# Delta heads: zeroed blocks by transfer, attention products per half, key activation after the gates

## The chip, the cores and the metric

The kernel runs on one core of a Trainium2 chip. The metric is the device time of one execution in microseconds (us). A change of the time is the median of several runs of the changed kernel against the median of runs of the kernel before.

## What is computed

The reference is a decoder of two layers on x (4 sequences of 256 tokens, 256 features, fp32). The change touches its first block alone, a gated delta rule with 16 key heads and 32 value heads of 128 features, worked in chunks. Cut to what matters (h is a head, the chunk is 64 tokens in the reference and 128 in the kernel):

```
y = silu(causal_conv4(x @ W_qkvz))            # q, k, v of every head; z is the gate
M    = strict_lower(k_b @ k.T * decay)
Tinv = inverse(eye + M)
u, w = Tinv @ v_b, Tinv @ (k_b * exp(g))
attn = lower(q @ k.T * decay)
for each chunk:
    v_new = u - w @ S
    o     = (q * exp(g)) @ S + attn @ v_new
    S     = S * exp(g_last) + kdecay.T @ v_new
out = rmsnorm(o * silu(z)) @ W_out
```

Behind it come a context mixing, routed experts, a latent attention, a cross attention and a gated MLP, which the change leaves alone.

## The kernel before, in words

Every engine (TensorE PE, VectorE DVE, ScalarE ACT, GpSimd POOL, and SP, which issues the transfers) has its own instruction list, written out by hand; semaphores alone order them. The function delta_heads runs 16 steps, one for each key head, and each step handles the two value heads that share the key (VR = 2) in two chunks (NC = 2): four groups g, each with a tile of 128 x 512 that holds four units of 128 x 128, one for each sequence b. The helper loop writes steps 0, 1, 14 and 15 out and loops over the pairs between. While head h is worked, the front of head h+1 (projection, convolution, activation, norms) is made alongside it.

A step in the order of TensorE's list (lines 674 to 739):

- KK and KQ: products of keys with keys and queries. VectorE masks them into KKm and KQm; VectorE multiplies E (the decays) with KKm into **M** (L1017), GpSimd multiplies E with KQm into **at** (L1138).
- Six of the eight front products of the next head (L585); ScalarE unpacks them (L753), VectorE convolves them (L877 to L881). The output of the head before follows (end, L619 and L631), which waits for GpSimd's output factor (L1127), then the last two front products.
- fill_z: the gate projection z (L609), four uses of a ring of two PSUM banks; ScalarE's gate (L766) empties each bank.
- The inverse. M is cut into 16 x 16 diagonal blocks and the rest. The diagonal blocks go through DRAM so that they come to lie one on each partition: SP stores them in eight transfers (L545), loads them as prob (L547), VectorE inverts them by substitution in 15 steps, each a multiplication (L1036) and a reduction (L1038) that waits for it, SP stores the inverse (L549) and loads it back in eight transfers into the diagonal blocks of **TdT** (L552), whose other elements were set to zero once. The rest is **C**, M with the diagonal blocks zeroed, which GpSimd makes by a multiplication with a mask (L1143). TensorE forms the products LT and L of C and TdT and then L2T (L640); ScalarE empties them (L782).
- F_SS: sums of squares of the next head's keys and queries by 32 products with a column of ones (L593), from GpSimd's squares (L1104), which are kept in the tiles of M once M is stored and C is made. norms and GpSimd's norm_pow follow.
- solve(0): four rounds of products into two PSUM banks y (L647), each copied by ScalarE (L786, y_copy), to X. Then the attention products O (L640, KX with at), the state S0 (KX with kd), KS and QS, solve(1), the second pair of attention products, and F_KT of the next head (L598).

ScalarE's silu (L761) finishes the four convolved tiles of the next head; silu 0 is the keys, 1 the queries. GpSimd's square j waits for silu j. ScalarE's list runs in order: unpack 6 and 7, silu 0, four gates, the copies of LT, L and L2T with silu 1 and 2 between the pairs, solve(0), silu 3, and so on; ahead of the head's end come the decays (Exp, L813). The table of activation functions is loaded twice a head.

The work ring has four PSUM banks (w), the front ring two (f), y two.

Of the kernel before, what the change touches and what calls it, by code (L numbers as in the profile page):

```python
# [14 lines left out]
ALU = mybir.AluOpType  # L15
# [3 lines left out]
P = 128  # L19
B, T, DIM = 4, 256, 256  # L20
# [133 lines left out]
def constants(nc, K):  # L154

    with ExitStack() as ctx:
        t = Tools(nc, ctx, "c_")
        made, loaded = t.sem("made"), t.sem("loaded")
        block = ctx.enter_context(nc.Block())

        @block.sync
        def _(sp):
            for c in range(NC):
                sp.dma_start(K["xs"][:, c * B:(c + 1) * B, :],
                             K["x_dram"].rearrange("b (c p) d -> c p b d", p=P)[c]).then_inc(loaded, 16)
            sp.wait_ge(loaded, 16 * NC)

        @block.gpsimd
        def _(pool):
            n = 0  # L170
            for name in ("ident", "ones", "upper", "strict_lower", "off_blocks"):
                pool.memset(K[name][:, :], 0.0 if name == "ident" else 1.0).then_inc(made, 1)
                n += 1
            pool.memset(K["minus_half"][:, :], -0.5).then_inc(made, 1)
            pool.wait_ge(made, n + 1)

            pool.affine_select(out=K["ident"][:, :], in_=K["ident"][:, :], compare_op=ALU.not_equal, fill=1.0,
                               base=0, pattern=[[-1, P]], channel_multiplier=1)

            pool.affine_select(out=K["upper"][:, :], in_=K["upper"][:, :], compare_op=ALU.is_ge, fill=0.0,  # L180
                               base=0, pattern=[[1, P]], channel_multiplier=-1)

            pool.affine_select(out=K["strict_lower"][:, :], in_=K["strict_lower"][:, :], compare_op=ALU.is_gt,
                               fill=0.0, base=0, pattern=[[-1, P]], channel_multiplier=1)

            v = K["off_blocks"][:, :].rearrange("p (b j) -> p b j", j=16)
            pool.affine_select(out=v, in_=v, compare_op=ALU.is_ge, fill=0.0, base=-16,
                               pattern=[[-16, P // 16], [0, 16]], channel_multiplier=1).then_inc(made, 1)
            pool.wait_ge(made, n + 2)
# [59 lines left out]
HK, HV, DK = 16, 32, 128  # L249
VR = HV // HK  # L250
TAPS = 4
SUB = 16
# [120 lines left out]
def delta_heads(nc, K):  # L373
# [34 lines left out]
    with ExitStack() as ctx:  # L408
# [30 lines left out]
        M = [M_all[:, g, :] for g in range(NG)]  # L439
        C = [t.sb(f"C{g}", [P, B * P]) for g in range(NG)]  # L440
        KX = [t.sb(f"KX{j}", [P, B * P]) for j in range(4)]
# [14 lines left out]
        first_order = ogT[0:VR]  # L456
        sq = [M[0:2], M[2:4]]
        to_sub = K["scr_d"]
# [8 lines left out]
         g_loaded, e_raw, e_abs,  # L467
         e_ready, m_ready, at_ready, c_ready, d_stored, d_loaded, sub_done, t_stored, t_loaded,
         u_ready, u_sq, f_part, f_pow, f_ready, uf_ready, dve_sem, taps_in, dve_first, x_ready) = (
            t.sem(s) for s in (  # L470
                "setup", "w_loaded", "wz_loaded", "f_mul", "wo_loaded", "conv_done", "silu_done", "sq_done",
                "rn_ready",
                "sc_ready", "g_loaded", "e_raw", "e_abs", "e_ready", "m_ready", "at_ready", "c_ready", "d_stored",
                "d_loaded", "sub_done", "t_stored", "t_loaded", "u_ready", "u_sq", "f_part", "f_pow",
# [4 lines left out]
        block_of = lambda a, k: a[:, :, :].rearrange("p g (b t) -> p (g b) t", b=B)[  # L479
            SUB * k:SUB * (k + 1), :, SUB * k:SUB * (k + 1)]  # L480
        tokens4 = lambda a, c, b: a[:, b * T + c * P:b * T + (c + 1) * P]
        over = lambda mask: broadcast(mask[:, :], 1, B)
# [28 lines left out]
        def _(sp):  # L511
# [25 lines left out]
            def body(s, more, prev):  # L537
# [8 lines left out]
                sp.wait_ge(d_stored, s.count(16 * NSUB, 16 * NSUB))  # L546
                sp.dma_start(prob[:, :, :], to_sub.rearrange("u k i j -> (u k) i j")).then_inc(d_loaded, 16)  # L547
                sp.wait_ge(sub_done, s.count(1, 1))
                sp.dma_start(from_sub.rearrange("u k i j -> (u k) i j"), inv[:, :, :]).then_inc(t_stored, 16)  # L549
# [14 lines left out]
            sp.wait_ge(d_stored, 16 * NSUB * HK)  # L564
            sp.wait_ge(t_stored, 16 * HK)

        @block.tensor
        def _(pe):
# [105 lines left out]
            def body(s, more, prev):  # L674
# [23 lines left out]
                pe.wait_ge(t_loaded, s.count(16 * NSUB, 16 * NSUB))  # L698
                pe.wait_ge(c_ready, s.count(NG, NG))
                for pair in range(2):  # L700
                    gs = (2 * pair, 2 * pair + 1)
                    for g in gs:
                        four(s, names["LT", g], lambda b: unit(C[g], b), lambda b: unit(TdT[g], b))
                        four(s, names["L", g], lambda b: unit(TdT[g], b), lambda b: unit(C[g], b))
                    for g in gs:
                        work.wait_emptied(pe, s, names["LT", g])
                        work.wait_emptied(pe, s, names["L", g])
                        four(s, names["L2T", g], lambda b: unit(nL[g % 2], b), lambda b: unit(nLT[g], b))
# [4 lines left out]

                solve(s, 0)
                for a in range(VR):
                    pe.wait_ge(y_read[a], s.count(Y_USES, 5))
                pe.wait_ge(at_ready, s.count(NG, NG))
                for a in range(VR):
                    four(s, O_USE[a], lambda b: unit(at[a], b), lambda b: unit(X[a], b))
# [14 lines left out]
                for a in range(VR):  # L734
                    pe.wait_ge(y_read[a], s.count(Y_USES, 9))
                for a in range(VR):
                    four(s, O_USE[2 + a], lambda b: unit(at[2 + a], b), lambda b: unit(X[a], b))
# [6 lines left out]
        def _(act):  # L744
# [76 lines left out]
            def body(s, more, prev):  # L821
# [9 lines left out]
                if more:  # L831
                    for f in range(6, 8):
                        unpack(nxt, f)
                    silu(nxt, 0)
                for k in range(4):
                    gate(s, more, k)
                for pair in range(2):
                    gs = (2 * pair, 2 * pair + 1)
# [259 lines left out]
        def _(pool):  # L1098
# [31 lines left out]
            def body(s, more, prev):  # L1130
# [8 lines left out]
                if prev:  # L1139
                    output_factor(prev, 1)  # L1140
                for g in range(NG):
                    pool.wait_ge(m_ready, s.count(NG, g + 1))
                    pool.tensor_tensor(tile4(C[g]), tile4(M[g]), over(K["off_blocks"]), ALU.mult).then_inc(c_ready, 1)  # L1143
                if more:
                    pool.wait_ge(d_stored, s.count(16 * NSUB, 16 * NSUB))
                    pool.wait_ge(c_ready, s.count(NG, NG))
                    square(nxt, 0)
                    square(nxt, 1)
                    norm_pow(nxt)
# [1463 lines left out]
def program(nc, dram, out, stages=range(6)):  # L2613
    K = dict(dram)
    with ExitStack() as ctx:
        keep = Tools(nc, ctx, "k_")
        K["xs"] = keep.sb("xs", [P, NT, DIM])
        K["xnT"] = keep.sb("xnT", [P, KC, TOK])
        for name in ("ident", "ones", "upper", "strict_lower", "off_blocks"):
            K[name] = keep.sb(name, [P, P])  # L2620
# [81 lines left out]
```

## Time and profile before

| what | value |
|---|---|
| median of three runs | 2440.23 us (2440.04 to 2440.66) |
| the profiled execution | 2439.5 us |
| its span, first to last instruction | 2437.7 us |
| TensorE busy | 2159.3 us, 89% |
| VectorE busy | 1516.2 us, 62% |
| ScalarE busy | 1211.6 us, 50% |
| GpSimd busy | 650.5 us, 27% |
| mean granted clock of TensorE | 0.900 of full speed |

The profile is one execution recorded by the hardware. Times in its timelines are microseconds from the start of the span. PE is TensorE's matmul, PEld its weight load, SPq the issue of transfers. A line such as L640 names the line of the kernel; where a helper issues an instruction it is the helper's line, so L640 stands for all products that the helper four makes, and the tiles tell them apart. Tiles of one kind share a name: d_KX holds KKm, KQm, X and Y, d_w the four work banks. What stands in square brackets is the time that the engine stood idle before the instruction, and what ended it.

### The profile page before, as it was taken

The numbers are of one execution on the slowest core, as the hardware profiler recorded it, in microseconds if no ns is written. First come the engines' busy times: TensorE is split into PE (matmuls) and PEld (weight loads), VectorE is DVE, ScalarE is ACT, GpSimd is POOL, SyncE is SP. The second block draws the span as 40 slices with busy tenths as digits, with TensorE's granted clock in tenths as the row PEclk, the third lists the DMA queues.
The fourth block names the chain that finished last, engine by engine and source line by source line (L and its number), as shares of the span: only waits on it lengthen the run. The fifth ranks groups of instructions, "written<-read, shape, count | busy, mean of one in ns | idle before, by whom it ended". The sixth has DMA issues, their size and how long they took to land. (4 is left out here: it accounts for less than half of the span.)

```text
span 2437.7 us, 37330 instructions
## 1 busy us (share of the span) xinstructions
PE 2159.3 (89%) x13108; PEld 1734.5 (71%) x13108; DVE 1516.2 (62%) x2701; ACT 1211.6 (50%) x2713; POOL 650.5 (27%) x396
## 2 busy tenths in 40 slices
PE   4799999999999999999999886699969998699977
PEld 2588778778777877877877885488856665366646
DVE  6756865866785686686678523655456665644443
ACT  4365556565566565656556543233325554344332
POOL 0333442442343244243234401000023332200010
PEclk8799999999999999999999897799989999755569
DMA  3111101201210110120120000211000101430010
GB/s 107 47 25 57 44 23 58 61 8 55 61 44 24 57 44 24 57 61 9 55 61 18 5 10 11 61 50 49 15 24 26 26 26 37 124 84 1 1 39 18
DMA packets 148383, 98.16 MB, mean 40 GB/s; under 512 B 85924, under 2 KB 123814, under 8 KB 148200
## 3 DMA queue, kind: packets, MB, share of 16 engines
q1 hardware_dynamic: 148200, 95.81, 14.1%
q8 instruction: 104, 1.70, 0.3%
q14 instruction: 79, 0.65, 0.1%
HBM read 84.10 MB, written 11.67 MB: 39 GB/s over the span
## 5 line engine op out<-in xcount | busy, mean ns | idle before, releaser
L753 ACT ACTIVATE d_padded<-d_f 64x256 f32<-64x256 f32 x512 | 194.3, 379 | 231.7 <-PE d_f L585 220.9
L786 ACT ACTIVATE d_KX<-d_y 128x512 f32<-128x512 f32 x256 | 152.9, 597 | 150.5 <-PE d_y L647 150.5
L1120 POOL TENSOR_TENSOR d_fb<-d_fb,k_minus_half 128x8 f32<-128x8 f32 x32 | 53.7, 1679 | 523.9 <-DVE d_fb L979 523.9
L2323 DVE TENSOR_REDUCE y_nmax<-y_s 128x4 f32<-128x1024 f32 x64 | 78.3, 1225 | 109.7 <-PE y_s L2134 109.7
L609 PE MATMUL d_f<-a_w_z,k_xnT 128*128 128x256 f32 x512 | 120.6, 390 | 17.4 <-ACT d_z L766 12.8
L609 PEld LDWEIGHTS d_f<-a_w_z,k_xnT 128*128 128x128 f32 x512 | 96.4, 193 | 47.8 <-ACT d_z L766 18.4
L1138 POOL TENSOR_TENSOR d_at<-d_E,d_KX 128x512 f32<-128x512 f32 x64 | 121.7, 1932 | 4.9 <-DVE d_KX L1006 4.9
L1036 DVE TENSOR_TENSOR d_prod<-d_inv,d_prob 128x1 f32<-128x1 f32 (+14 forms) x240 | 112.4, 468 | 12.5 <-DMA d_prob<-scr_d 4.8
L631 PE MATMUL d_w<-d_w_out,d_ogT 128*128 128x256 f32 x512 | 116.7, 387 | 0.6
L585 PE MATMUL d_f<-a_w_v,d_quarters 128*128 128x512 f32 x256 | 116.9, 600 | 0.0
L1057 DVE TENSOR_TENSOR d_nLT<-d_w,d_z 128x512 f32<-128x512 f32 x32 | 22.1, 692 | 148.0 <-PE d_w L640 147.6
L631 PEld LDWEIGHTS d_w<-d_w_out,d_ogT 128*128 128x128 f32 x512 | 98.1, 194 | 15.7 <-issue 2.5
L1079 DVE TENSOR_TENSOR d_nLT<-d_w,d_nL 128x512 f32<-128x512 f32 x32 | 22.0, 688 | 129.5 <-PE d_w L640 129.5
L1104 POOL TENSOR_TENSOR d_M<-d_kT 128x512 f32<-128x512 f32 x32 | 48.3, 1530 | 189.0 <-ACT d_kT L761 189.0
L1127 POOL TENSOR_TENSOR d_L2T<-d_nLT,d_fo 128x512 f32<-128x512 f32 x64 | 92.7, 1469 | 5.8 <-DVE d_fo L984 5.8
L1143 POOL TENSOR_TENSOR d_C<-d_M,k_off_blocks 128x512 f32<-128x512 f32 x64 | 93.1, 1481 | 2.5 <-DVE d_M L1017 2.5
L879 DVE SCALAR_TENSOR_TENSOR d_vT<-d_padded,d_tap,d_vT 128x1024 f32<-128x1024 f32 x64 | 92.1, 1440 | 2.3
L585 PEld LDWEIGHTS d_f<-a_w_v,d_quarters 128*128 128x128 f32 x256 | 45.7, 189 | 61.7 <-issue 37.3
L1104 POOL TENSOR_TENSOR d_M<-d_qT 128x512 f32<-128x512 f32 x32 | 50.2, 1589 | 146.9 <-ACT d_qT L761 146.9
L805 ACT ACTIVATE d_junk<-d_nLT 128x128 f32<-128x128 f32 x256 | 79.0, 309 | 13.7 <-DVE d_nLT L1082 5.2
L640 PE MATMUL d_w<-d_TdT,d_C 128*128 128x128 f32 x512 | 71.0, 283 | 16.5 <-DMA d_TdT<-scr_t 16.5
L640 PE MATMUL d_w<-d_KX,d_at 128*128 128x128 f32 x512 | 64.7, 280 | 23.5 <-issue 23.5
(432 smaller groups left out, 6013.9 us busy)
## 6 DMA issues: line engine op xcount, KB each, us to landing
d_g_row<-g_rows SPq DMA_DIRECT2D x32, 512.0 KB, 4.6
a_w_k<-W_qkvz SPq DMA_DIRECT2D x16, 512.0 KB, 5.1
a_w_q<-W_qkvz SPq DMA_DIRECT2D x16, 512.0 KB, 6.0
a_w_v<-W_qkvz SPq DMA_DIRECT2D x16, 512.0 KB, 7.0
a_w_z<-W_qkvz SPq DMA_DIRECT2D x16, 256.0 KB, 3.3
d_w_out<-W_out SPq DMA_DIRECT2D x16, 256.0 KB, 2.9
f_w<-W1T SPq DMA_DIRECT2D x22, 128.0 KB, 2.2
f_w<-W3T SPq DMA_DIRECT2D x22, 128.0 KB, 2.3
```

Of the source, the lines that this page charges most:

```text
L585: last = pe.matmul(bank[:, :], own, w_in[min(j, 2)][:, k, :], start=(k == 0), stop=(k == KC - 1))
L609: last = pe.matmul(front.bank(s, f)[:, i * 256:(i + 1) * 256], xnT[:, k, columns(2 * j + i)], w_in[3][:, k, :], start=(k == 0), stop=(k == ...
L631: last = pe.matmul(work.bank(s, base + YO + j)[:, i * 256:(i + 1) * 256], unit(ogT[2 * c + a], b), w_out[:, a, :], start=(a == 0), stop=(a ...
L640: last = pe.matmul(unit(work.bank(s, u), b), lhsT(b), rhs(b), start=True, stop=True)
L753: last = act.activation(padded[j % NCB][64 * half:64 * (half + 1), 2 * (f % 2) + i, TAPS - 1:], front.bank(s, f)[64 * i:64 * (i + 1), half ...
L786: act.activation(out[:, :], ybank[a][:, :], ACT.Copy).then_inc(y_read[a], 1)
L879: link(dve.scalar_tensor_tensor(out=y, in0=src[:, :, k:k + T], scalar=w[:, j, k:k + 1], in1=y, op0=ALU.mult, op1=ALU.add))
L1036: ch.link(dve.tensor_tensor(prod[:, 0:i, 0:i], inv[:, 0:i, 0:i], broadcast(prob[:, i, 0:i], 1, i), ALU.mult))
L1104: pool.tensor_tensor(sq[j][half][:, :], v, v, ALU.mult).then_inc(sq_done, 1)
L1127: pool.tensor_tensor(tile4(ufac[g]), tile4(usil[g]), col4(fo[:, g % 2, :], g // 2), ALU.mult).then_inc(uf_ready, 1)
L1138: pool.tensor_tensor(at[g][:, :], E[g][:, :], KQm[c][:, :], ALU.mult).then_inc(at_ready, 1)
L1143: pool.tensor_tensor(tile4(C[g]), tile4(M[g]), over(K["off_blocks"]), ALU.mult).then_inc(c_ready, 1)
```

## The change

1. The mask off_blocks and the tiles C are gone. M itself is used in the place of C: once the eight stores of the diagonal blocks have landed and the load of prob is issued, SP issues eight transfers that copy a block of zeros of TdT (partitions 0 to 15, columns 16 to 31 of each unit, never written after the start) over the diagonal blocks of M. TensorE waits for their semaphore, m_cleared, where it waited for c_ready. GpSimd's squares of the next head get tiles of their own (squared, in the space of C) and no longer wait for the stores and for C.
2. The attention products wait per half: the first four for the first value head's copy, the next four for the second's, in both chunks. The wait for at moves ahead of them.
3. ScalarE's activation of the next head's keys (silu 0) moves behind the four gates.

```diff
@@ constants
-            for name in ("ident", "ones", "upper", "strict_lower", "off_blocks"):
+            for name in ("ident", "ones", "upper", "strict_lower"):
...
-            v = K["off_blocks"][:, :].rearrange("p (b j) -> p b j", j=16)
-            pool.affine_select(out=v, in_=v, compare_op=ALU.is_ge, fill=0.0, base=-16,
-                               pattern=[[-16, P // 16], [0, 16]], channel_multiplier=1).then_inc(made, 1)
@@ delta_heads, tiles
-        C = [t.sb(f"C{g}", [P, B * P]) for g in range(NG)]
+        squared = [t.sb(f"squared{g}", [P, B * P]) for g in range(NG)]
-        sq = [M[0:2], M[2:4]]
+        sq = [squared[0:2], squared[2:4]]
+        zero_block = TdT_all[:, :, :].rearrange("p g (b t) -> p (g b) t", b=B)[0:SUB, :, SUB:2 * SUB]
@@ SP, body
                 sp.dma_start(prob[:, :, :], to_sub.rearrange("u k i j -> (u k) i j")).then_inc(d_loaded, 16)
+                for k in range(NSUB):
+                    sp.dma_start(block_of(M_all, k), zero_block).then_inc(m_cleared, 16)
                 sp.wait_ge(sub_done, s.count(1, 1))
@@ TensorE, body
-                pe.wait_ge(c_ready, s.count(NG, NG))
+                pe.wait_ge(m_cleared, s.count(16 * NSUB, 16 * NSUB))
...
-                        four(s, names["LT", g], lambda b: unit(C[g], b), lambda b: unit(TdT[g], b))
-                        four(s, names["L", g], lambda b: unit(TdT[g], b), lambda b: unit(C[g], b))
+                        four(s, names["LT", g], lambda b: unit(M[g], b), lambda b: unit(TdT[g], b))
+                        four(s, names["L", g], lambda b: unit(TdT[g], b), lambda b: unit(M[g], b))
...
                 solve(s, 0)
+                pe.wait_ge(at_ready, s.count(NG, NG))
                 for a in range(VR):
                     pe.wait_ge(y_read[a], s.count(Y_USES, 5))
-                pe.wait_ge(at_ready, s.count(NG, NG))
-                for a in range(VR):
                     four(s, O_USE[a], lambda b: unit(at[a], b), lambda b: unit(X[a], b))
...
                 solve(s, 1)
                 for a in range(VR):
                     pe.wait_ge(y_read[a], s.count(Y_USES, 9))
-                for a in range(VR):
                     four(s, O_USE[2 + a], lambda b: unit(at[2 + a], b), lambda b: unit(X[a], b))
@@ ScalarE, body
                     for f in range(6, 8):
                         unpack(nxt, f)
-                    silu(nxt, 0)
                 for k in range(4):
                     gate(s, more, k)
+                if more:
+                    silu(nxt, 0)
@@ GpSimd, body
-                for g in range(NG):
-                    pool.wait_ge(m_ready, s.count(NG, g + 1))
-                    pool.tensor_tensor(tile4(C[g]), tile4(M[g]), over(K["off_blocks"]), ALU.mult).then_inc(c_ready, 1)
                 if more:
-                    pool.wait_ge(d_stored, s.count(16 * NSUB, 16 * NSUB))
-                    pool.wait_ge(c_ready, s.count(NG, NG))
                     square(nxt, 0)
                     square(nxt, 1)
```

## Rows read from the trace of the kernel before

**Rows 1.** The head of the profile's page.

```profile
span 2437.7 us, 37330 instructions
```

**Rows 2.** TensorE's waits, 36 to 1470 us: total us, times, longest us.

```profile
PE d_w L640 <- DMA d_TdT<-scr_t: 16.5, 16, 5.6
PE d_f L609 <- ACT d_z L766: 12.8, 14, 0.9
```

**Rows 3.** Groups by line, 36 to 1470 us: busy us, mean ns | idle before, releaser.

```profile
L640 PE MATMUL d_w<-d_KX,d_L2T 128*128 128x128 f32 x512 | 71.4, 298 | 0.0
L640 PE MATMUL d_w<-d_KX,d_at 128*128 128x128 f32 x512 | 64.7, 280 | 23.5 <-issue 23.5
```

**Rows 4.** Timeline of TensorE in one steady head: start, us, instruction [idle before].

```profile
542.62 3.72 PE L609 MATMUL d_f<-a_w_z,k_xnT 128*128 128x256 f32 x16
547.25 3.72 PE L609 MATMUL d_f<-a_w_z,k_xnT 128*128 128x256 f32 x16 [0.91 <-ACT d_z L766]
551.38 1.16 PE L640 MATMUL d_w<-d_TdT,d_C 128*128 128x128 f32 x8 [0.41 <-DMA d_TdT<-scr_t]
...
562.36 3.63 PE L593 MATMUL d_f<-k_ones,d_M 128*128 128x1 f32 x32
```

**Rows 5.** Timeline of ScalarE, the same head.

```profile
544.22 1.28 ACT L761 ACT_TABLE_LOAD   x1
545.52 1.06 ACT L761 ACTIVATE d_kT<-d_kT 128x1024 f32<-128x1024 f32 x1
546.60 1.08 ACT L766 ACTIVATE d_z<-d_f 128x512 f32<-128x512 f32 x2
...
557.62 1.05 ACT L761 ACTIVATE d_qT<-d_qT 128x1024 f32<-128x1024 f32 x1
```

**Rows 6.** Timeline of VectorE, the same head: first, fourth and fifth multiplication.

```profile
532.28 1.22 DVE L1036 TENSOR_TENSOR d_prod<-d_inv,d_prob 128x1 f32<-128x1 f32 x1
...
536.21 1.00 DVE L1036 TENSOR_TENSOR d_prod<-d_inv,d_prob 128x16 f32<-128x16 f32 x1
...
537.45 0.19 DVE L1036 TENSOR_TENSOR d_prod<-d_inv,d_prob 128x25 f32<-128x25 f32 x1
```

**Rows 7.** Timeline of GpSimd, the same head: the masks and the query squares.

```profile
531.24 5.93 POOL L1143 TENSOR_TENSOR d_C<-d_M,k_off_blocks 128x512 f32<-128x512 f32 x4
...
558.74 3.22 POOL L1104 TENSOR_TENSOR d_M<-d_qT 128x512 f32<-128x512 f32 x2 [8.67 <-ACT d_qT L761]
```

**Rows 8.** Timeline of SP's issues, the same head.

```profile
522.01 3.77 SPq L545 DMA_DIRECT2D scr_d<-d_M  x8
527.03 0.34 SPq L547 DMA_DIRECT2D d_prob<-scr_d  x1
544.18 0.34 SPq L549 DMA_DIRECT2D scr_t<-d_inv  x1
```

**Rows 9.** Timelines of the first head; its last row is M of a steady head.

```profile
116.00 2.08 PE L640 MATMUL d_w<-d_TdT,d_C 128*128 128x128 f32 x8 [5.60 <-DMA d_TdT<-scr_t]
...
81.31 10.99 DVE L1017 SCALAR_TENSOR_TENSOR d_M<-d_E,d_s,d_KX 128x128 f32<-128x128 f32 x16
...
86.20 1.31 POOL L1143 TENSOR_TENSOR d_C<-d_M,k_off_blocks 128x512 f32<-128x512 f32 x1 [0.23 <-DVE d_M L1017]
...
92.38 1.28 POOL L1143 TENSOR_TENSOR d_C<-d_M,k_off_blocks 128x512 f32<-128x512 f32 x1 [0.75 <-DVE d_M L1017]
...
517.70 4.29 DVE L1017 SCALAR_TENSOR_TENSOR d_M<-d_E,d_s,d_KX 128x128 f32<-128x128 f32 x16
```

**Rows 10.** Timelines of the last head: first and third slow multiplication, triangular products.

```profile
1397.22 0.94 DVE L1036 TENSOR_TENSOR d_prod<-d_inv,d_prob 128x1 f32<-128x1 f32 x1 [4.80 <-DMA d_prob<-scr_d]
...
1399.61 1.00 DVE L1036 TENSOR_TENSOR d_prod<-d_inv,d_prob 128x9 f32<-128x9 f32 x1
...
1415.38 1.32 PE L640 MATMUL d_w<-d_TdT,d_C 128*128 128x128 f32 x8 [3.50 <-DMA d_TdT<-scr_t]
```

**Rows 11.** Groups by line, 36 to 1470 us: the first products of each solve.

```profile
L647 PE MATMUL d_y<-d_vpp,d_TdT 128*128 128x128 f32 x512 | 84.0, 333 | 0.7 <-issue 0.7
```

More of the change, by code:

```diff
@@ L183, in _ @@
             pool.affine_select(out=K["strict_lower"][:, :], in_=K["strict_lower"][:, :], compare_op=ALU.is_gt,
-                               fill=0.0, base=0, pattern=[[-1, P]], channel_multiplier=1)
-            v = K["off_blocks"][:, :].rearrange("p (b j) -> p b j", j=16)
-            pool.affine_select(out=v, in_=v, compare_op=ALU.is_ge, fill=0.0, base=-16,
-                               pattern=[[-16, P // 16], [0, 16]], channel_multiplier=1).then_inc(made, 1)
+                               fill=0.0, base=0, pattern=[[-1, P]], channel_multiplier=1).then_inc(made, 1)
             pool.wait_ge(made, n + 2)
@@ L467, in delta_heads @@
          g_loaded, e_raw, e_abs,
-         e_ready, m_ready, at_ready, c_ready, d_stored, d_loaded, sub_done, t_stored, t_loaded,
+         e_ready, m_ready, at_ready, m_cleared, d_stored, d_loaded, sub_done, t_stored, t_loaded,
          u_ready, u_sq, f_part, f_pow, f_ready, uf_ready, dve_sem, taps_in, dve_first, x_ready) = (
@@ L472, in delta_heads @@
                 "rn_ready",
-                "sc_ready", "g_loaded", "e_raw", "e_abs", "e_ready", "m_ready", "at_ready", "c_ready", "d_stored",
+                "sc_ready", "g_loaded", "e_raw", "e_abs", "e_ready", "m_ready", "at_ready", "m_cleared", "d_stored",
                 "d_loaded", "sub_done", "t_stored", "t_loaded", "u_ready", "u_sq", "f_part", "f_pow",
@@ L565, in _ @@
             sp.wait_ge(t_stored, 16 * HK)
+            sp.wait_ge(m_cleared, 16 * NSUB * HK)
         @block.tensor
@@ L2618, in program @@
         K["xnT"] = keep.sb("xnT", [P, KC, TOK])
-        for name in ("ident", "ones", "upper", "strict_lower", "off_blocks"):
+        for name in ("ident", "ones", "upper", "strict_lower"):
             K[name] = keep.sb(name, [P, P])
```

## The prediction

> **What bounds the kernel now.** I read the views in this order: busy times and span, TensorE's waits over the delta heads (36 to 1470 us), groups of instructions by line, then the timeline of every engine through one steady head, the first and the last one. The span is 2437.7 us [rows 1]. The sixteen delta heads fill its first 1.4 ms: from the triangular products of the first head at 116.00 to those of the last at 1415.38 [rows 9, 10] is 86.6 us a head. All that the change touches lies there. TensorE works almost without a break, so a head becomes shorter only by what TensorE stands still. Three of its waits concern this change. It waits 16.5 us in all for the inverted blocks (TdT) to come back from DRAM and 12.8 us, 0.9 in each of 14 heads, for ScalarE's z gates [rows 2]. And before the attention products (KX, at) it sits idle for 23.5 us, 0.73 for each of 32 pairs; the profile calls that "issue", but the code there waits for ScalarE's copies of both halves, and the products (KX, L2T), which wait for their copies one half at a time, sit idle for 0.0 us [rows 3].
>
> The steady head shows how the first two hang together. TensorE makes the first two z banks from 542.62, waits 0.91 for a free one, goes on at 547.25 for 3.72 us and then stands 0.41 us until TdT lands; the triangular products (LT) start at 551.38 [rows 4]. ScalarE loads its table at 544.22, runs the next head's key activation at 545.52 (1.06 us), and only then the first gates at 546.60 [rows 5]: the 0.91 is the activation ahead of them. TdT is late because the substitution on VectorE is. Its first four multiplications take 1.22 to 1.00 us each, though on a handful of elements; the fifth takes 0.19 [rows 6]. In just that time GpSimd works at the four masks C, 5.93 us from 531.24 [rows 7], and the fifth starts as the last mask ends.
>
> **Part 1, zeros by transfer.** Removed: four GpSimd masks a head; added: eight small transfers that overwrite the diagonal blocks of M, on SP's queue behind the load of prob and ahead of the wait for the substitution. With GpSimd idle the four multiplications fall from about 4.3 to 0.8 us, so sub_done comes 3.5 us earlier. SP stores inv at 544.18 [rows 8], and LT starts 7.20 later [rows 4]; after the change TdT is there by 547.9. TensorE then gets to LT at 547.25 + 3.72 = 550.97 by its own work, or 550.06 if part 3 also holds, so the wait is gone with 2 us to spare. In the 14 steady heads that is 16.5 less the first head's 5.60 [rows 9] and the last head's 3.50 [rows 10]: **7.4 us**.
>
> The clearing transfers are not in the trace. The nearest rows are the eight stores of the same blocks: issued from 522.01 in 3.77 us, and all landed when prob is issued at 527.03, 5.0 us [rows 8]. For the value I take those 5.0 us: issued from 527.4, the zeros lie there at 532.4, 17.7 us before TensorE asks. A shorter time gains nothing; up to four times as long, 20 us, is the upper bound that I keep (a rival below). The next wait on SP, for sub_done, ends after 540 and is not delayed by 3.8 us of issue. Nothing else reads M between: the squares get a buffer of their own, so their waits for the stores fall away too; they were waiting for ScalarE anyway.
>
> First head: M takes 10.99 us on VectorE against 4.29 in a steady head; its last three groups run in step with the four masks, the first of which starts at 86.20 and the last at 92.38 [rows 9], 2.06 us apart. Alone a group takes a quarter of 4.29, so 3 x (2.06 - 1.07) = **3.0 us** that the stores, prob and TdT start earlier; the wait there is 5.60, long enough to give it all. Last head: three multiplications of about 0.98 beside the masks [rows 10], 0.8 less each, so **2.4 us** of its 3.50.
>
> The constant that is dropped at the start costs half a microsecond of GpSimd while the input is on its way: nothing.
>
> **Part 2, attention products by half.** The wait for at_ready moves ahead of the halves; GpSimd makes at ahead of the masks, so that wait costs nothing in either place. Each pair then behaves like (KX, L2T): the first four products run while the second half is copied. 32 x 0.73 = **23.5 us** [rows 3], with no cover to lose, as what follows (S0, the next head's KK) only needs TensorE. VectorE's and GpSimd's work for the output starts from the first of these products and moves with it, so TensorE's wait for GpSimd's output factor stays as it is. Bounds: 0 and 23.5; I take the whole since the same pattern stands at 0.0.
>
> **Part 3, the activation behind the gates.** The first gate starts at 545.5, where the activation did, and is done at 546.1; TensorE needs the bank at 542.62 + 3.72 = 546.34 [rows 4]. All of 12.8 us goes [rows 2]. The activation then ends at about 551.8, some 0.6 us after the first LT bank is full; four banks stand between, and TensorE needs the emptied ones first for L2T at 553.7, so it costs nothing. GpSimd's key squares move from 546.7 to 551.8 and with 3.22 us [rows 7] end at 555.0, before the query activation (557.62 less 1.3) [rows 5]. The query squares end at 561.96, just 0.40 before the norm sums that need them at 562.36 [rows 4, 7]; both move by the same 1.3 us.
>
> What the start of an activation after a table load costs is a place where the Trainium skill speaks against the change. Here it is 1.30 us from the start of the load to the start of the work [rows 5]. "ScalarE: Activation LUTs", section "What ACT_TABLE_LOAD costs", counts 1.28 us and a drain of 1.38 more for each switch, 2.66 in all; the row does not bear the drain out.
>
> **Sum.** 7.4 + 3.0 + 2.4 + 23.5 + 12.8 = 49.1 us. The profiled execution took 2439.5 us (its span is 2437.7); the median of the three runs is 0.7 above it. 2439.5 - 49.1 + 0.7 = **2391 us**, 2.0% less. About 0.2%, 5 us, is what a measurement of this kernel can tell from no change.
>
> One cost I can't fix: after the one-column norm sums the products (vpp, TdT) take 84.0 us where 512 others of their size take 64.7 [rows 3, 11]. These 19.3 us depend on where TensorE's slow stretches fall, and the heads now get another period. Half of it may vanish or come on top: 10 us to either side, 2381 to 2401, is the likeliest case's own range.
>
> **Rivals.**
> The norm sums become the next wait. They had 0.40 us to spare, and GpSimd's squares run beside VectorE's convolutions. If a pair took half as long again, 4.8 us, TensorE would wait 1.2 us in 14 heads: +17, 2408. For it: the thin margin; against: VectorE is through its convolutions some 3.5 us earlier, so less of it runs beside them. Chance 0.11.
>
> The gates don't get earlier: if the first activation after the load can't start before 546.60, where the second one did [rows 5], TensorE's 0.91 stays: 2391 + 12.8 = 2404. By the skill's 2.66 us it would be so. The activation at 545.52 speaks against it. Chance 0.05.
>
> The change doesn't do what it says: the slow multiplications have another cause than the masks. Then TdT lands when it did, the gates' gain turns into waiting for it, and the first and last head give nothing: 2440 - 23.5 = 2417. Against: the fifth multiplication. Chance 0.06.
>
> Slower: the zeros clog the queue. They go from SBUF to SBUF in 16-element pieces, and the store of inv is queued behind them. At 5.0 us that is harmless. It decides once they need over 16.8 us, from 527.4 to 544.18, where the store is issued now; at 20.1 us the store moves 3.3 us later in each of 16 heads, +53, less 23.5 of part 2: 2469. Break-even is at 18.3 us. For it: nothing but that no such transfer is in the trace. Chance 0.05.
>
> **The numbers.** The forecast has 0.73. The range takes in its own range, the gates' case and the late squares, and a few us at the low end for waits that shrink along: 2378 to 2408; the third and fourth rival and what I overlooked are left out. Faster by over 0.2%: 0.93; within 0.2%, between the last rival and the others: 0.02; slower: 0.05.
>
> **What would show it.** Right: the first four multiplications of the substitution at about 0.2 us; no wait for TdT in steady heads, about 1 us in the last; (KX, at) with idle near 0; gates directly behind the table load and no wait before the second half of z; steady heads about 2.9 us shorter. Wrong: a wait before the norm sums or for m_cleared, a store of inv that lands late, or a wait before (KX, at) that only moved to the second half.

## The result, and the profile after

The changed kernel takes **2375.85 us** (median of 4 runs, 2367.67 to 2380.13) against 2440.14 us (4 runs, 2438.54 to 2440.66) for the kernel before: ratio **0.9734**, 95% interval 0.9707 to 0.976. It is 64.3 us faster where 49 were forecast, and 2 us below the low end of the predicted range. The profiled execution took 2367.67 us, the shortest of the four; its span is 2366.0 us.

The first view is the list of TensorE's waits over the delta heads of the changed kernel, 36 to 1400 us (total us, times, longest us).

```profile
PE d_w L619 <- POOL d_L2T L1126: 24.3, 16, 6.7
PE d_f L593 <- POOL d_squared L1103: 12.8, 1, 12.8
PE d_w L640 <- issue: 11.2, 5, 2.3
...
PE d_w L640 <- DMA d_TdT<-scr_t: 6.8, 1, 6.8
```

Both waits of [rows 2] are gone: the z gates don't appear at all, and the inverted blocks are waited for once, in the first head. The wait at L593 is the norm sums of the first head, which stood there before too. What is left is GpSimd's output factor (24.3 us) and a pause called "issue" at the end of some heads (11.2 us in 5 of them, before the first products with kT of the next head). The five pauses stand at every second head, where the loop over the pairs of heads jumps back: its six rounds make five jumps. The profile names nothing that TensorE waits for there, and no run tried the jump as their cause.

The groups by line of the same stretch answer to [rows 3] and [rows 11].

```profile
L647 PE MATMUL d_y<-d_vpp,d_TdT 128*128 128x128 f32 x512 | 76.9, 313 | 0.7 <-issue 0.7
L640 PE MATMUL d_w<-d_KX,d_L2T 128*128 128x128 f32 x512 | 71.0, 297 | 0.0
L640 PE MATMUL d_w<-d_KX,d_at 128*128 128x128 f32 x512 | 64.3, 279 | 0.0
L593 PE MATMUL d_f<-k_ones,d_squared 128*128 128x1 f32 x512 | 62.8, 257 | 12.8 <-POOL d_squared L1103 12.8
...
L640 PE MATMUL d_w<-d_kT 128*128 128x128 f32 x256 | 36.5, 303 | 11.2 <-issue 11.2
```

The attention products have no idle time before them any more. The last row is where the pause stands. Three rows of the same view of the kernel before, 36 to 1470 us, are needed further down:

```profile
L640 PE MATMUL d_w<-d_TdT,d_C 128*128 128x128 f32 x512 | 71.0, 283 | 16.5 <-DMA d_TdT<-scr_t 16.5
L593 PE MATMUL d_f<-k_ones,d_M 128*128 128x1 f32 x512 | 64.9, 261 | 12.8 <-POOL d_M L1104 12.8
...
L640 PE MATMUL d_w<-d_kT 128*128 128x128 f32 x256 | 34.3, 291 | 9.5 <-issue 9.5
```

The timeline of one steady head, the changed kernel (start, us, instruction, in brackets the idle time before it), answers to [rows 4 to 8].

```profile
520.29 7.27 PE L609 MATMUL d_f<-a_w_z,k_xnT 128*128 128x256 f32 x32
527.39 1.05 PE L640 MATMUL d_w<-d_TdT,d_M 128*128 128x128 f32 x8
538.26 3.63 PE L593 MATMUL d_f<-k_ones,d_squared 128*128 128x1 f32 x32
...
521.89 1.28 ACT L764 ACT_TABLE_LOAD   x1
523.19 0.60 ACT L764 ACTIVATE d_z<-d_f 128x512 f32<-128x512 f32 x1
528.09 1.05 ACT L759 ACTIVATE d_kT<-d_kT 128x1024 f32<-128x1024 f32 x1
...
509.96 0.15 DVE L1035 TENSOR_TENSOR d_prod<-d_inv,d_prob 128x1 f32<-128x1 f32 x1
511.12 0.18 DVE L1035 TENSOR_TENSOR d_prod<-d_inv,d_prob 128x16 f32<-128x16 f32 x1
...
505.10 5.17 SPq L546 DMA_DIRECT2D d_M<-d_TdT  x8
518.26 0.36 SPq L548 DMA_DIRECT2D scr_t<-d_inv  x1
...
534.65 3.02 POOL L1103 TENSOR_TENSOR d_squared<-d_qT 128x512 f32<-128x512 f32 x2 [2.43 <-ACT d_qT L759]
```

All 32 z matmuls run in one piece and the triangular products follow without a gap. The first gate stands directly behind the table load, the key activation after the gates. The multiplications take 0.15 to 0.18 us where they took 1.22 to 1.00 [rows 6]. SP issues the eight zeros in 5.17 us, from 505.10 to 510.27, and is free again when it has inv to store at 518.26. The squares end at 537.67, 0.6 us before the norm sums.

### The profile page after: what moved, and what is told of

The parts are those of the page before. It is cut to its first block and busy times, and to the rows that moved or that the text cites. A ratio compares the mean times of both kernels' runs of the same rounds, so it can differ in the third digit from the quotient of the medians.

```text
span 2366.0 us, 37382 instructions
## 1 busy us (share of the span) xinstructions
PE 2136.8 (90%) x13108; PEld 1726.4 (73%) x13108; DVE 1455.2 (62%) x2701; ACT 1207.1 (51%) x2713; POOL 557.1 (24%) x330
## 5 line engine op out<-in xcount | busy, mean ns | idle before, releaser
L1119 POOL TENSOR_TENSOR d_fb<-d_fb,k_minus_half 128x8 f32<-128x8 f32 x32 | 53.7, 1677 | 488.4 <-DVE d_fb L978 488.4
L1103 POOL TENSOR_TENSOR d_squared<-d_kT 128x512 f32<-128x512 f32 x32 | 50.5, 1597 | 350.8 <-ACT d_kT L759 350.8
L1967 POOL TENSOR_TENSOR l_e<-l_e,l_inv 128x512 f32<-128x512 f32 (+1 forms) x32 | 46.9, 1466 | 143.8 <-DVE l_inv L1931 137.3
L2153 PE MATMUL y_t<-y_qs,y_ks 24*128 24x256 f32 x256 | 77.7, 455 | 1.2 <-ACT y_whole L2253 0.7
L647 PE MATMUL d_y<-d_vpp,d_TdT 128*128 128x128 f32 x512 | 76.9, 313 | 0.7 <-issue 0.7
L640 PE MATMUL d_w<-d_TdT,d_M 128*128 128x128 f32 x512 | 68.8, 278 | 6.8 <-DMA d_TdT<-scr_t 6.8
L2156 PE MATMUL y_t<-y_max_row,y_ones_r 2*128 2x256 f32 x256 | 74.3, 410 | 0.0
```

Of the source, the lines that this page charges most:

```text
L647: last = pe.matmul(unit(ybank[a], b), unit(lhsT, b), unit(rhs, b), start=(e % 4 == 0 and b == 0), stop=False, skip_group_check=True)
L2153: pe.matmul(bank[:, ck * T:(ck + 1) * T], group(ks, j, ROWS)[:, s, b * T + ck * P:b * T + (ck + 1) * P], group(qs, j, ROWS)[:, s, b * T:(b ...
```

## The experiments

Every kernel was run beside the kernel before on the same chip. Its median there was 2438.06 us for the first four kernels, 2434.46 for the next four and 2439.2 for the last four (all its runs: 2427.86 to 2443.24). Differences below are taken within a group.

### One part at a time

**Attention products by half, alone.** In the kernel before:

```
 solve(s, 0)
+pe.wait_ge(at_ready, s.count(NG, NG))
 for a in range(VR):
     pe.wait_ge(y_read[a], s.count(Y_USES, 5))
-pe.wait_ge(at_ready, s.count(NG, NG))
-for a in range(VR):
     four(s, O_USE[a], ...)
...
```

> Part 2 alone on the kernel before. If a wait is worth the idle time that its row shows (0.73 us, 32 of them), it saves 23.5 us: 2417 us. If it is worth the distance from start to start, 0.90 us as the changed kernel's timeline has it, it saves 29 us: 2411 us, and the products (KX, at) start 1.84 us after the products before them in place of 2.74. If the wait only moves behind the attention products, 2440 us. Where the slow stretch behind the norm sums falls may add or take up to 10 us, so the start-to-start distance decides between the first two.

Measured: 2413.51 us (2413.05 to 2419.25), ratio 0.9917 [0.989, 0.9945], 24.6 us less. The timeline of this kernel:

```profile
500.28 2.01 PE L647 MATMUL d_y<-d_KX,d_nLT 128*128 128x128 f32 x16
502.12 2.01 PE L640 MATMUL d_w<-d_KX,d_at 128*128 128x128 f32 x16
```

The distance that was to decide is 1.84 us, so each wait was worth 0.90 and the 32 of them 28.8 us. The idle time before (KX, at) is 0.0 while the other two waits stay, 15.9 us for TdT and 12.8 for the gates. So this part needs neither of the others. Not all of what it saves arrives: the pause at the end of the heads grows from 9.5 to 11.6 us, and the products behind it get slower:

```profile
L640 PE MATMUL d_w<-d_kT 128*128 128x128 f32 x256 | 39.8, 321 | 11.6 <-issue 11.6
```

In the kernel before they took 34.3 us. The two together take back 7.6 of the 28.8 us; 4.7 come on top from the slow stretches told below. That makes 25.9, and the two profiled executions lie 2439.5 - 2413.74 = 25.8 us apart.

**Activation behind the gates, alone.** In the kernel before:

```
-    silu(nxt, 0)
 for k in range(4):
     gate(s, more, k)
+if more:
+    silu(nxt, 0)
```

> Part 3 alone. By the prediction's working the gates gain nothing alone: TdT lands when it did, so the wait of about 0.9 us before the second half of z goes and the wait for TdT grows from 0.4 to 0.8 us to about 1.3 to 1.7 us in each steady head: 2440 us, 1 us less in the first head. The rival, that the gates' wait counts alone: 14 times 0.9 to 1.1 us, 2425 to 2427 us.

Measured: 2437.66 us (2432.76 to 2442.31, 10 runs), ratio 1.0002 [0.999, 1.0014]: nothing. TensorE's waits of this kernel, where the gates no longer stand:

```profile
PE d_w L640 <- DMA d_TdT<-scr_t: 30.3, 16, 4.4
```

What the gates gave, the inverted blocks took: their wait grows by 13.8 us, from 16.5 [rows 2]. The two waits stand in series on one chain, as the prediction read it from the steady head, and this part is worth something only behind part 1.

**Zeros by transfer, alone** (the changed kernel with the other two edits undone).

> Part 1 alone. TdT lands about 3.9 us earlier, the wait for it is gone in steady heads and the wait of 0.9 us for the gate stays: 14 times 0.53 us by the idle rows or 0.70 us from start to start, and 3 and 2.4 us in the first and last head: 13 to 15 us, 2425 to 2427 us. If the transfers or the new buffer for the squares bring more than that, it is faster than 2420 us.

Measured: 2414.73 us (2412.42 to 2416.79), ratio 0.9915 [0.9889, 0.9941], 23.3 us less, well over what was expected. TensorE's waits:

```profile
PE d_f L609 <- ACT d_z L766: 12.8, 14, 0.9
...
PE d_w L640 <- DMA d_TdT<-scr_t: 7.7, 1, 7.7
```

The wait went as it should, so the surplus was not in the waits. It led to the two findings below.

**Zeros and gates together** (the changed kernel with the halves undone).

> Parts 1 and 3 together, without the halves. The gates' wait is now worth its full length, 14 times 0.91 by the idle rows or 1.07 us from start to start, on top of part 1: 26 to 30 us, 2410 to 2414 us. If the parts don't need each other, it is the sum of the two runs with one part each.

Measured: 2409.71 us (2408.26 to 2417.68), ratio 0.9903 [0.9871, 0.9934], 28.4 us less: only 5 more than zeros alone, though neither wait is left (6.7 us for TdT, in the first head). With the halves' 24.6 that makes 53.0, and all three together give 63 to 64, 10 to 11 more. What of that is accounted for is told under the slow stretches.

### What a wait costs

The timelines of the attention products, first of the kernel before, then of the kernel after (start, us, instruction):

```profile
572.98 2.01 PE L647 MATMUL d_y<-d_KX,d_L2T 128*128 128x128 f32 x16
574.83 2.01 PE L647 MATMUL d_y<-d_KX,d_nLT 128*128 128x128 f32 x16
577.57 2.02 PE L640 MATMUL d_w<-d_KX,d_at 128*128 128x128 f32 x16 [0.73 <-issue]
```

```profile
550.73 2.01 PE L647 MATMUL d_y<-d_KX,d_nLT 128*128 128x128 f32 x16
552.57 2.01 PE L640 MATMUL d_w<-d_KX,d_at 128*128 128x128 f32 x16
```

From start to start it is 2.74 us with the wait and 1.84 without: **0.90 us saved, not 0.73**. A row of 16 matmuls is 2.01 us long, but where rows run through, the next one starts 1.84 to 1.85 us after it (572.98 to 574.83): a row's recorded end lies some 0.17 us behind the start of the next. Behind a wait that overlap is lost, so the idle time that a row shows is 0.17 us too small for the price of the wait. The profile models where a matmul ends; the starts are what to measure by. For 32 z matmuls the two rows of [rows 4] with their wait take 3.72 + 0.91 + 3.72 = 8.35 us and the one row after 7.27, which is 1.08 less and not 0.91.

The Trainium skill fits this: "TensorE: Matmul & The Clock Gate", section "Single matmul latency", counts some 166 ns, at the faster clock, that a single matmul needs beyond its streaming, and the section "Step-by-step: what each phase is for" lets the drain of one matmul overlap with the next. The page measured bf16; the 0.17 us here are fp32.

61 waits went (32 attention pairs, 14 gates, 15 for TdT): 61 x 0.17 = 10.4 us that no idle time shows.

### Slow stretches behind the norm sums

**The changed kernel once more**, no edit.

> The changed kernel once more. Its four times lie 12 us apart where those of the kernel before lie 2 us apart. If the slow stretch behind the norm sums makes that spread, the sum of the norm sums, the first products (vpp, TdT) and the first (KX, L2T) over 15 heads is 7.67 us a head plus an excess, and the time follows the excess: the profile at 2367.7 us had 21 us of it, so a profile at 2376 us should have about 29. If something else makes it, the excess stays near 21 us whatever the time.

Measured: 2371.32 us (2369.09 to 2372.18), ratio 0.9729 [0.971, 0.9747]. The profiled execution took 2370.61 us, 2.9 more than the first one, and the excess (what the three rows take above 7.67 us, over all heads) is the same 21.1 us in both. So the stretches behind the norm sums don't account for that difference; an execution as slow as 2376 us was not profiled, and what makes the spread of the runs stays open.

The view by windows of the kernel after (start:end, length; busy us and instructions of PE, PEld, DVE, ACT, POOL; granted clock; DMA) holds two neighbouring heads:

```profile
611.00:692.00 81.00, 79.25 (x536) 67.52 (x535) 58.62 (x116) 51.77 (x117) 26.01 (x15) 1.00 0.20 48
692.00:778.00 86.00, 82.73 (x531) 71.50 (x531) 58.10 (x116) 51.42 (x116) 26.11 (x15) 0.94 0.20 46
```

And the timeline of TensorE behind the norm sums of each:

```profile
623.03 3.63 PE L593 MATMUL d_f<-k_ones,d_squared 128*128 128x1 f32 x32
626.53 2.03 PE L647 MATMUL d_y<-d_vpp,d_TdT 128*128 128x128 f32 x16
628.39 2.01 PE L640 MATMUL d_w<-d_KX,d_L2T 128*128 128x128 f32 x16
...
703.54 3.97 PE L593 MATMUL d_f<-k_ones,d_squared 128*128 128x1 f32 x32
707.37 3.76 PE L647 MATMUL d_y<-d_vpp,d_TdT 128*128 128x128 f32 x16
710.92 3.18 PE L640 MATMUL d_w<-d_KX,d_L2T 128*128 128x128 f32 x16
```

The second head takes 86.50 us from its first triangular products to those of the next head, the first one 80.51. Of these 6 us, 3.2 are lost behind the norm sums, without a wait: 10.91 us for the three rows against 7.67. The granted clock fell to the lower of its two levels (1.2 of 2.4 GHz) during the one-column sums or behind them; 16 products then take 3.76 us, nearly twice 2.03. Most of the rest is one of the five pauses (2.25 us) and the products behind it, which take 3.62 us there instead of 1.95; the 0.94 of the window's granted clock covers both places.

In this execution 11 of the 15 heads with norm sums lose time behind them, each either 1.6 or 3.2 us and 21.1 in all; in the repeated one it is 10 heads and again 21.1 us; in the kernel before it is 14 heads and 30.7 us. The same shows in the groups (vpp, TdT), (KX, L2T) and the sums, added up for each profiled execution: before 84.0 + 71.4 + 64.9 = 220.3 us; after 210.7; halves alone 215.6; zeros alone 213.9; zeros and gates 225.2. This accounts for much of what didn't add up above: zeros and gates lost 4.9 us here, the halves won 4.7, the three together won 9.6, 9.8 more than the parts. Between the profiled executions 14 to 17 us are missing (10 to 11 between the medians); the rest is not assigned. Of the zeros' surplus, 8 to 10 us, it is 6.4.

To test that the sums bring them about, the sums got more columns, all with the same values, of which one is read (the same sum computed 32 times over):

```
-last = pe.matmul(bank[:, j * NT + m:j * NT + m + 1],
+last = pe.matmul(bank[:, (j * NT + m) * 32:(j * NT + m + 1) * 32],
...
-                 K["ones"][:, 0:1], start=True, stop=True)
+                 K["ones"][:, 0:32], start=True, stop=True)
```

**32 columns, in the changed kernel.**

> The changed kernel with 32 columns of ones in place of one in each norm sum (the same sums, 32 times over; VectorE reads every 32nd column). If the one-column products are what lets TensorE slow down, the first products behind them run at full speed, about 2.0 us in place of up to 3.8, and 20 to 30 us are saved: 2350 us. If the products just take longer with more columns and the slow stretch stays, 2376 us or more.

Measured: 2357.42 us (2356.93 to 2362.25), ratio 0.9679 [0.9659, 0.9699]: 13.9 us less than the changed kernel, some 7 short of what was expected. (vpp, TdT) stays at 75.8 us, (KX, L2T) falls to 65.4. Eight of 15 heads still lose time behind the sums, but 1.6 us each and none 3.2: 13.4 us in all against 21.1. That is 7.7 of the 13.9 us; the products behind the pause give 3 to 4 more (33.4 us against 36.5 and 37.1).

**32 columns, in the kernel before.**

> The same 32 columns in the kernel before. Its excess behind the norm sums is 31 us over 15 heads: 2410 us if the one-column products are the cause, 2440 us or more if not. With this and the run above, the change is compared where the slow stretches are out of both: then it should be worth 60 us, the start-to-start value of its waits, and not 64.

Measured: 2425.4 us (2419.39 to 2433.09, 10 runs), ratio 0.996 [0.9943, 0.9977], 9.1 us less. The change is then worth 2425.4 - 2357.42 = 68.0 us, not the 60 that would be left if the slow stretches were out of both; (vpp, TdT) is still 76.9 us here, so they were not. Nine heads still lose 18 us behind the sums, against 31.

**Up to 128 columns, in the changed kernel** (each product overwrites the repeats of the one before it, but not its first column):

```
+last = pe.matmul(bank[:, (j * NT + m) * 32:min((j * NT + m) * 32 + P, 512)],
...
+                 K["ones"][:, 0:min(P, 512 - (j * NT + m) * 32)], start=True, stop=True)
```

> As with 32 columns of ones, but up to 128 for each norm sum (a later product overwrites all but the first 32 of an earlier one). With 32 columns the products (vpp, TdT) still took 75.8 us where 64.3 are due, and seven of sixteen heads kept a slow stretch. If wider products remove the rest, 10 us more are saved: 2347 us. If the stretches that are left have another cause, or the sums themselves get longer, 2357 us or more.

Measured: **2351.64 us** (2349.27 to 2354.43), ratio **0.9644** [0.9627, 0.9661]. The groups by line of this kernel:

```profile
L640 PE MATMUL d_w<-d_KX,d_L2T 128*128 128x128 f32 x512 | 64.6, 279 | 0.0
...
L647 PE MATMUL d_y<-d_vpp,d_TdT 128*128 128x128 f32 x512 | 63.7, 278 | 0.7 <-issue 0.7
L593 PE MATMUL d_f<-k_ones,d_squared 128*128 128x128 f32 (+3 forms) x512 | 61.1, 280 | 12.7 <-POOL d_squared L1103 12.7
```

Both groups now take what 512 such products take elsewhere (64.3), and the sums themselves take no longer although they make many times the columns. In all 15 heads the 16 products behind the sums now take 2.03 us. With one column on the same chip (the doubled zeros, below) 9 heads lose time there, with 128 columns none, and none in the run of both at the end. This shows that the narrow sums bring about the slow stretches behind them, and this version has the shortest median of all that were run. The slow products behind the pauses stay (36.9 us).

### Whether the masks made the multiplications slow

**Four GpSimd multiplications put back** into the changed kernel where the masks were. They work on other data (at times a constant, into a tile that nothing reads), so nothing but their time and their access to memory is added:

```
+for g in range(NG):
+    pool.wait_ge(m_ready, s.count(NG, g + 1))
+    pool.wait_ge(at_ready, s.count(NG, NG))
+    busy.link(pool.tensor_tensor(tile4(idle_tile), tile4(at[g]), over(K["upper"]), ALU.mult))
```

> The changed kernel with four GpSimd multiplications a head where the masks were (at times a constant, into a tile that nothing reads), so that GpSimd is as busy as before and all else stays changed. If GpSimd's work is what slowed the substitution, its first four multiplications go back from 0.2 to about 1.0 us, TdT lands some 3.9 us later, about 1.9 us after TensorE is ready, in each steady head: about 27 us lost and 3 to 5 more in the first and last head, 2405 us. If the new order or the transfers freed it, nothing changes: 2376 us.

Measured: 2419.68 us (2415.28 to 2420.17), ratio 0.9922 [0.9902, 0.9942]: 48.4 us more than the changed kernel, and more than was expected. The timeline of GpSimd and VectorE in a steady head:

```profile
523.39 6.29 POOL L1148 TENSOR_TENSOR d_idle_tile<-d_at,k_upper 128x512 f32<-128x512 f32 x4
...
524.43 1.22 DVE L1037 TENSOR_TENSOR d_prod<-d_inv,d_prob 128x1 f32<-128x1 f32 x1
525.69 0.15 DVE L1039 TENSOR_REDUCE d_inv<-d_prod 128x1 f32<-128x1 f32 x1
525.88 1.13 DVE L1037 TENSOR_TENSOR d_prod<-d_inv,d_prob 128x4 f32<-128x4 f32 x1
...
528.59 1.12 DVE L1037 TENSOR_TENSOR d_prod<-d_inv,d_prob 128x16 f32<-128x16 f32 x1
529.95 0.19 DVE L1037 TENSOR_TENSOR d_prod<-d_inv,d_prob 128x25 f32<-128x25 f32 x1
```

The fifth multiplication starts 0.27 us after the last GpSimd one ends (523.39 + 6.29 = 529.68), and it is fast. The cause is GpSimd's work beside them, and not what the masks read or wrote. The reductions between them, which read one tile, are not slow: 0.15 us for the first. "SBUF — State Buffer" of the Trainium skill, section "Who interferes with whom", names this case: a VectorE instruction with two inputs from SBUF contends with a GpSimd instruction that reads SBUF, and the order of issue decides which of the two is blocked. The trace agrees: the four multiplications, with two inputs, are slow while GpSimd's four instructions run (6.29 / 4 = 1.57 us each), and the reductions are not.

The groups by line show where the 48 us go:

```profile
L642 PE MATMUL d_w<-d_TdT,d_M 128*128 128x128 f32 x512 | 75.1, 294 | 34.4 <-DMA d_TdT<-scr_t 34.4
...
L642 PE MATMUL d_w<-d_M,d_TdT 128*128 128x128 f32 x512 | 72.6, 288 | 0.0
```

The wait is 34.4 us against 6.8, and with 0.17 for each of 15 more waits some 30; the products behind it take 6 us more, those with the two tiles exchanged 4 more (68.5 in the changed kernel), and the first head's wait before z is 4.5 us against 1.5. That is 43; the remaining 5 are not assigned. This kernel is 14.8 us faster than the kernel before, where the halves alone gave 24.6: if the halves give as much beside the gates, the multiplications put back cost some 10 us more than the masks did. Halves and gates without the zeros would show it, and were not run.

### The new transfers

**Eight more zero transfers a head**, into a spare tile, ahead of the others:

```
+for k in range(NSUB):
+    sp.dma_start(block_of(spare_all, k), zero_block).then_inc(m_cleared, 16)
 for k in range(NSUB):
     sp.dma_start(block_of(M_all, k), zero_block).then_inc(m_cleared, 16)
```

> The changed kernel with eight more transfers of zeros a head, of the same shape into a tile that nothing reads, queued ahead of the eight into M. If the queue has room, the sixteen are issued in some 10.3 us behind prob, before the substitution is done 13 us after prob, and nothing changes: 2372 to 2376 us. If transfers of this shape hold up what is queued behind them, the store of inv and the loads of TdT come late; they have 2.0 us to spare, and each us beyond costs 16 us.

Measured: 2369.92 us (2366.59 to 2370.74), ratio 0.9716 [0.97, 0.9733]: no more than the changed kernel took. TensorE's waits:

```profile
PE d_w L643 <- DMA d_TdT<-scr_t: 9.8, 2, 8.7
```

In the first and the last head TdT comes some 2 and 1 us later; in the 14 between, twice the transfers are still hidden.

### The next wait

**GpSimd's output factor ahead of the third at product**, as it is now the largest wait:

```
+                    if prev and g == 1:
+                        output_factor(prev, 1)
-                if prev:
-                    output_factor(prev, 1)
```

> The changed kernel with GpSimd's output factor moved between the second and the third of its four at products, for the wait that is now TensorE's largest: 24.3 us for the output factor, 1.1 us in each of 14 heads. If it goes, each is worth 0.17 us more than its idle time: 18 us saved, 2354 us. If the two at products that now run behind it slow VectorE's convolution or reach into the substitution (which starts 1 us after GpSimd is through now), TdT comes later; it has 2.0 us to spare, so 2354 us still, or up to 2372 us if it needs more.

Measured: 2376.36 us (2371.01 to 2381.32), ratio 0.9734 [0.9714, 0.9755]: no gain. TensorE's waits:

```profile
PE d_w L631 <- ACT d_ogT L816: 18.5, 14, 1.4
```

Of the 24.3 us only 6.7 are left, in the last head, and 18.5 stand one step further, before the output projection, where ScalarE's copies are now what comes last.

**Both, wide sums and the factor first.**

> Sums with up to 128 columns and the output factor ahead, together on the changed kernel. If the two don't touch each other, the sum of their gains: about 42 us less than the changed kernel, 2330 us.

Measured: 2354.43 us (2351.21 to 2358.65), ratio 0.9657 [0.964, 0.9675]: not better than the wide sums alone.

## Why the prediction was right or wrong

The direction, the mechanism of each part and the place of every saving held. The number was 15 us too high, and the range's low end 2 us.

**The step that failed is the pricing of each wait by its idle time**: "32 x 0.73 = **23.5 us**", "All of 12.8 us goes" and "**7.4 us**" in the steady heads. Measured from start to start, the attention products give 32 x 0.90 = 28.8, the gates 14 x 1.08 = 15.1, TdT in the steady heads 7.4 + 14 x 0.17 = 9.8 (this one worked out). Together 53.7 in place of 43.7: the idle time left out some 10 us of the gain.

**First head**, "**3.0 us**": the products start at 112.19 against 116.00 [rows 9], 3.8 earlier. M gave its share as worked out (7.95 us against 10.99, 3.04); the rest is again the multiplications: the eleventh and the twelfth ran beside GpSimd's key squares (0.98 and 0.71 us, 0.28 and 0.31 after), which now come later.

**Last head**, "**2.4 us** of its 3.50": the whole 3.5. The timeline of the changed kernel:

```profile
1323.42 3.77 SPq L542 DMA_DIRECT2D scr_d<-d_M  x8
1328.44 0.34 SPq L544 DMA_DIRECT2D d_prob<-scr_d  x1
...
1346.74 1.05 PE L640 MATMUL d_w<-d_TdT,d_M 128*128 128x128 f32 x8
```

Here prob is issued 5.02 us after the first store. In the kernel before it was 6.34 (1388.92 to 1395.26), 1.3 us more than in its steady heads. Why the stores landed late there was not tried.

So the terms come to 28.8 + 15.1 + 9.8 + 3.8 + 3.5 = 61.0 us where 49.1 were written. Some is given back at the ends of heads: the five pauses grow from 9.5 to 11.2 us and the products behind them from 34.3 to 36.5, 3.9 together. That was not foreseen ("with no cover to lose, as what follows (S0, the next head's KK) only needs TensorE"). It came with the halves, in whose run alone the pauses grew to 11.6 us, and not with zeros and gates (8.3); why is open.

**The slow stretches**, "10 us to either side": the profiled execution gained 220.3 - 210.7 = 9.6 us. Profile against profile that is 61.0 - 3.9 + 9.6 = 66.7 of 2439.5 - 2367.7 = 71.8 us; of the other 5, some 2 are the triangular products (71.0 to 68.8 us), and 3 are not assigned. The median lies 8 us above that profiled execution. The term was right in kind and size, but the range was laid around too small a sum: with 61.0 the same working gives 2379 and 2369 to 2389, and the measured 2375.85 lies in it. That it lies so near 2379 is luck in part, as neither the 3.9 us given back nor the 9.6 gained are in that sum.

**The rivals.** The norm sums did not become the next wait: from the squares to the sums there are 0.6 us, where there were 0.4. The gates do start right behind the load, 1.30 us after its start (521.89 to 523.19), so the drain that the Trainium skill counts ("ScalarE: Activation LUTs", section "What ACT_TABLE_LOAD costs") is not seen here either. That something other than GpSimd's masks slowed the multiplications is excluded by the four put back. The zeros take 5.17 us to issue and 2.1 us each to land (median of 128), and doubled they cost nothing that the median shows: the 18.3 us of the break-even were far off.

**What would show it**: the signs came as named, except that no wait of 1 us was left in the last head, and that a head is shorter by more than "about 2.9 us": from the first triangular products to the last, 112.19 to 1346.74, it is 82.3 us a head against 86.6, 4.3 less, slow stretches among them.

## What to carry to other kernels

The idle time in front of a matmul is not what its wait costs: measure from start to start against the same rows where they run through, and add the difference (0.17 us here) for every wait that goes. Before parts of a change are added up, see whether their waits stand in series: one part alone can be worth nothing (1.0002) and still carry its share with the others. And work in GpSimd's idle time is not free if VectorE has many small instructions with two inputs beside it: each took 1.0 to 1.2 us here instead of 0.15 to 0.2.

## What was not expected of the hardware

Products with one column, 32 in a row on a TensorE that does not stand idle, were followed by stretches at the lower clock, which cost a head 1.6 or 3.2 us; with 32 columns the kernel took 13.9 us less, with up to 128 columns 18 to 20 us less (2351.64 against 2369.92 for the changed kernel with doubled zeros on the same chip, and against 2371.32), and the sums took no longer (61.1 us against 62.8). The four short GpSimd instructions cost more when put back (48.4 us) than taking the masks away alone gave (23.3). In part this is because TensorE, with the gates early, is at the triangular products sooner and waits longer for the inverted blocks (34.4 us against 16.5); the gates alone make that wait 30.3 us.

An issue of a zero transfer, SBUF to SBUF, takes SP longer than one of the same shape from DRAM: 5.17 us for eight against 3.76 for the loads of TdT in the same head. Either lands after 2.1 us (the medians).
